# Four of the six levels of a delta layer's inverses multiply 64 of 128 columns

## The edit

In levels 1, 4, 5 and 6 the matmuls read as moving operand, and write, only the column blocks that are read afterwards: 64 columns as 32, 4, 2 and 1 blocks of 2, 16, 32 and 64. Levels 2 and 3 keep all 128 columns. The stationary operands, the number of matmuls, the waits and the copies stay as they were.

```diff
         cols = lambda t, n, odd: t.rearrange("p (g two n) -> p g two n", two=2, n=n)[:, :, odd, :]
+        half = lambda t, k, odd: t if k in (2, 3) else cols(t, 1 << k, odd)
...
                             for hd in range(AH):
-                                ins = mm(bank[:, A[s], hd * P:(hd + 1) * P], M[:, s, hd, :], XT[:, s, hd, :])
+                                ins = mm(half(bank[:, A[s], hd * P:(hd + 1) * P], k, 1), M[:, s, hd, :], half(XT[:, s, hd, :], k, 1))
                             ins.then_inc(s_["q_ready"], 1)
...
                             if l < NL - 1:
                                 for hd in range(AH):
-                                    mm(bank[:, A[s], hd * P:(hd + 1) * P], QT[:, s, hd, :], X[:, s, hd, :])
+                                    mm(half(bank[:, A[s], hd * P:(hd + 1) * P], k, 0), QT[:, s, hd, :], half(X[:, s, hd, :], k, 0))
                             for hd in range(AH):
-                                ins = mm(bank[:, C[s], hd * P:(hd + 1) * P], X[:, s, hd, :], QT[:, s, hd, :])
+                                ins = mm(half(bank[:, C[s], hd * P:(hd + 1) * P], k, 1), X[:, s, hd, :], half(QT[:, s, hd, :], k, 1))
                             ins.then_inc(s_["xx_ready"], 1)
```

## What the kernel has to compute

```python
def step(S, inp):
    q_t, k_t, v_t, b_t = inp
    kS = jnp.einsum('bhk,bhkv->bhv', k_t, S)
    delta = (v_t - kS) * b_t[..., None]
    S = S + jnp.einsum('bhk,bhv->bhkv', k_t, delta)
    o_t = jnp.einsum('bhk,bhkv->bhv', q_t, S)
    return (S, o_t)
```

## Baseline

| what | value |
|---|---|
| median of 3 runs | 2766.57 us (2764.6 to 2767.02) |
| the profiled execution | 2762.53 us, its span 2760.7 us |
| TensorE matmuls, share of the span | 2186.7 us, 79% |
| TensorE weight loads, beside them | 1352.8 us, 49% |
| VectorE | 1954.2 us, 71% |
| ScalarE | 1225.2 us, 44% |
| mean granted TensorE clock | 0.891 |

### Its profile

The page is one execution under the profiler, slowest core; times in us unless marked ns, Lnnn a source line. Parts: engine busy times, 40 slices in busy tenths (PEclk is TensorE's granted clock), DMA queues, the critical chain, the costliest instruction groups (busy, mean ns, idle before and its releaser), DMA issues. The chain is left out here.

```text
span 2760.7 us, 28088 instructions
## 1 busy us (share of the span) xinstructions
PE 2186.7 (79%) x9417; PEld 1352.8 (49%) x9417; DVE 1954.2 (71%) x2098; ACT 1225.2 (44%) x2049; POOL 882.6 (32%) x549
## 2 busy tenths in 40 slices
PE   3604879798897988979798882169989999899987
PEld 2303624343343433334343331158778887788876
DVE  6710158878889788888979894767668676686765
ACT  1002456555565655656655551433433334333332
POOL 0063036656565565666666571000000000000000
PEclk7856989899999999999999996579989999899998
DMA  7012233333232332333332224400000000000000
GB/s 260 0 26 76 89 131 116 116 99 121 102 137 102 107 127 88 136 115 109 127 112 106 103 105 101 124 12 12 19 1 19 0 19 8 11 19 0 15 12 5
DMA packets 110232, 206.21 MB, mean 75 GB/s; under 512 B 10489, under 2 KB 87476, under 8 KB 93153
## 3 DMA queue, kind: packets, MB, share of 16 engines
q1 hardware_dynamic: 104288, 195.90, 20.4%
q0 software_dynamic: 5888, 9.61, 1.8%
HBM read 181.72 MB, written 27.26 MB: 76 GB/s over the span
## 5 line engine op out<-in xcount | busy, mean ns | idle before, releaser
L400 POOL TENSOR_TENSOR m_h<-m_h,m_crow 128x1024 f32<-128x1024 f32 x256 | 596.5, 2352 | 481.7 <-DVE m_h L707 298.9
L714 DVE TENSOR_TENSOR_SCAN m_h<-m_dA,m_h 128x1024 f32<-128x1024 f32 x256 | 577.0, 2279 | 193.6 <-ACT m_dA L498 188.7
L644 PE MATMUL m_psY<-m_h,mc_ident 128*128 128x512 f32 x768 | 367.1, 615 | 59.7 <-DVE m_h L720 55.3
L498 ACT ACTIVATE m_dA<-m_delta,m_negA 128x510 f32<-128x510 f32 x512 | 329.8, 679 | 169.9 <-DVE m_h L714 168.7
L707 DVE TENSOR_TENSOR m_h<-m_brow,m_dx 128x2048 f32<-128x2048 f32 x128 | 336.2, 2626 | 3.0 <-PE m_psY L644 2.6
L613 PE MATMUL m_psF<-m_G,mc_wf 128*128 128x512 f32 x640 | 297.8, 612 | 12.4 <-ACT m_Z L509 12.4
L644 PEld LDWEIGHTS m_psY<-m_h,mc_ident 128*128 128x128 f32 x768 | 148.2, 195 | 255.3 <-issue 176.6
L1453 PE MATMUL a_bank<-a_XT,a_M 128*128 128x128 f32 x1536 | 207.7, 289 | 46.9 <-DVE a_XT L1778 46.2
L1628 ACT ACTIVATE a_QT<-a_bank 128x256 f32<-128x256 f32 x192 | 74.6, 389 | 346.4 <-PE a_bank L1453 346.4
L1453 PEld LDWEIGHTS a_bank<-a_XT,a_M 128*128 128x128 f32 x1536 | 193.0, 201 | 66.4 <-DVE a_XT L1778 49.3
L613 PEld LDWEIGHTS m_psF<-m_G,mc_wf 128*128 128x128 f32 x640 | 121.3, 195 | 186.7 <-issue 161.0
(11 more groups left out here) (315 smaller groups left out, 3192.2 us busy)
## 6 DMA issues: line engine op xcount, KB each, us to landing
m_brow<-bc_scratch SPq DMA_DIRECT2D x64, 1024.0 KB, 4.7
m_crow<-bc_scratch SPq DMA_DIRECT2D x64, 1024.0 KB, 4.6
cr_convw<-in_convw SPq DMA_DIRECT2D x1, 5120.0 KB, 21.2
e_w<-in_w SPq DMA_DIRECT2D x16, 256.0 KB, 2.9
slots_scratch<-r_zeros SPq DMA_DIRECT2D x1, 2560.0 KB, 9.7
e_xs<-slots_scratch SPq DMA_DIRECT2D x8, 320.0 KB, 5.0
rows_scratch<-e_ys POOLq DMA_DIRECT2D x8, 320.0 KB, 4.7
xrows<-in_x SPq DMA_DIRECT2D x4, 512.0 KB, 5.4
```

The lines of the kernel that those rows point to most:

```text
L400: pool.tensor_tensor(hs, hs, crow[:, g % 2, 2 * k:2 * k + 2, :], ALU.mult).then_inc(hc_done, 1)
L498: ins = act.activation(dA[:, e % 2, n, :, 1:], dr, ACT.Exp, scale=negA[:, r, k:k + 1])
L644: mm = pe.matmul(psY[:, c, :], lhsT=ident[:], rhs=turned(h[:, un % NB, n, :]), start=False, stop=un >= 14 and n == last - 1)
L714: dve.tensor_tensor_scan(hq, dA[:, k].rearrange("p n s l -> p (n s l)"), hq, 0.0, ALU.mult, ALU.add).then_inc(scan_done, 1)
```

## Measured

The edit cost 0.55% of the run time.

The changed kernel takes 2781.93 us (median of 6 runs, 2775.3 to 2783.33) against 2766.55 us before (2759.1 to 2767.02): a ratio of 1.0055, 95% interval 1.004 to 1.0071. It is slower by about 15 us.

The account below looks back on a forecast made before the run. TensorE was taken to bound the changed stretch, paced by instructions and their weight loads: nothing off the stream, 1 to 2 us from groups ending sooner, nothing for the clock, so 2,765 us, range 2,752 to 2,786.

Parts of the forecast that it names:

- The pace goes by instructions: Narrowed matmuls on TensorE: about 0.11 us an instruction at any width; nothing saved, against 156 us if columns set the pace.
- A shorter last instruction of a group: Ends of narrowed groups where TensorE then waits: under 0.08 us sooner, ten hand-offs a pair, counted as 1 to 2 us.
- The waits ahead of level 2: TensorE's 2.00 and 3.68 us waits: end with VectorE's update of XT behind its other work, whenever level one ended.
- the likeliest case: Whole kernel: time within 0.2% of before, chance 0.57.
- four microseconds of 32- and 4-column matmuls: Stretch of the kernel before with granted clock 1.00, set against 0.65 where level 2 followed the longer wait.
- the sum: Whole kernel: only the 1 to 2 us from groups ending sooner was counted, for 2,765 us.
- the shorter wait: The 2.00 us wait ahead of level 2, after which its 16 matmuls took 2.31 us; 3.78 after the longer.
- the rival: Thinner level one drops the clock at the 2.00 us wait: 1.5 plus about 1 us a pair, 2,786 us; slower: 0.23.

## Looking back

### Why the prediction was wrong

The main cause of the measured outcome, 2781.93 us against 2766.55, is the lower clock of TensorE at level 2 of the inverses in the first of a pair's two chunks of tokens. With 64 columns in level 1, the granted clock falls from 2.4 to 1.2 GHz about the end of the 2.05 us wait for VectorE behind it (in the stretch that follows the wait it is 1.00 in the kernel before, 0.54 in the changed one), and the sixteen first instructions of level 2, unchanged themselves, take 3.52 to 3.78 us in the pairs of the loop in place of 2.31. The part from level 2 to level 3 there grew by 12.7 us over seven pairs, of 14.9 us for the whole layer. With level 1 alone put back to 128 columns the kernel took 2766.84 us, a ratio of 1.000; with nothing but level 1 of the first chunk narrowed it took 2779.84 us, a ratio of 1.0036.

The Trainium skill ("TensorE: Matmul & The Clock Gate", section "What's actually happening") says that the array's clock is throttled by default and that activity releases it. The trace agrees: 128 columns in level 1 and a 2.00 us wait left it at 1.00, 64 columns and nearly the same wait did not.

The steps of the prediction, one by one:

- The pace goes by instructions, each with a load of 128x128 weights, and not by columns, so that halving columns frees nothing in the stream: right. Sixteen instructions of 64 columns took 1.90 us, where 128 take 1.95 and 32 take 1.87. With levels 4 to 6 alone narrowed the ratio was 1.000 (0.999 to 1.001), where columns that set the pace would have given it well below one. The Trainium skill ("TensorE: Matmul & The Clock Gate", section "LDWEIGHTS (loading the stationary operand)") puts a load at the number of weight columns over 1.2 GHz, 107 ns for 128. At the full granted clock the trace comes near it, with sixteen loads in 1.87 us, about 0.12 us each; at the lower one they take 3.49 us, 0.22 each, and there the measurement decides.
- A shorter last instruction of a group would be worth 1 to 2 us: right in kind, and nothing came of it in the end. With levels 4 to 6 alone narrowed, the part from level 4 to level 5 became 0.05 us shorter in either chunk (5.75 us in place of 5.80 in the first), 0.7 us over the eight pairs; the part from level 2 to level 3 of the second chunk lost about as much (8.21 against 8.15 in most pairs).
- The waits ahead of level 2 end with VectorE's own work and do not hang on level 1: right. In the first chunk the wait is 2.05 us after the change, 2.00 before. In the second it is 3.63 us in place of 3.68 in every other pair of the loop; in the others level 1 of that chunk ran partly at the lower clock, and the wait shrank to 0.65 to 0.78 us, yet from the start of level 1 to that of level 2 it stayed 9.54 us. The two rows are levels 1 and 2 of such a chunk in the changed kernel:

```profile
2245.76 2.24 PE L1454 MATMUL a_bank<-a_XT,a_M 128*128 128x64 f32 x16 [0.72 <-DVE a_XT L1779]
...
2255.30 3.47 PE L1454 MATMUL a_bank<-a_XT,a_M 128*128 128x128 f32 x16 [0.65 <-DVE a_XT L1779]
```

- The step that failed: thinner streaming was taken not to move the clock in the likeliest case, because the clock had stood at 1.00 through four microseconds of 32- and 4-column matmuls; the sum had nothing for the clock, and its fall at the shorter wait was only the rival, at 0.23 for anything slower. That evidence did not carry. Those matmuls had no wait among them or behind them, came behind 128- and 352-column work, and were parted by six instructions of 512 columns, in this row of the kernel before:

```profile
2341.84 2.74 PE L1453 MATMUL a_bank<-a_xT,lc_wqkv 128*128 128x512 f32 x6
```

  Behind the 64 columns of level 1 stands a wait of 2 us, and there the clock fell, which cost 12.7 us; with 128-column matmuls put into that wait it did not fall there. Even where the evidence was taken, the clock of the changed kernel fell right behind the 32-column matmuls in three of the six pairs of the loop, where it had stood at 1.00 before. Narrow levels ahead are not enough for that: with levels 4 to 6 alone narrowed, or level 1 alone, it fell there in none of the six. Two stretches of the changed kernel, the first with the 32-column matmuls, the second with the 512- and 4-column ones that follow; the number after the busy times is the granted clock:

```profile
2349.00:2353.00 4.00, 4.00 (x34) 3.70 (x32) 2.96 (x5) 2.32 (x7) 0.00 (x0) 1.00 0.19 57
2353.00:2359.00 6.00, 6.00 (x23) 3.46 (x23) 5.52 (x8) 3.28 (x8) 0.00 (x0) 0.72 0.00 0
```

- The rival itself, that thinner streaming in level 1 lets the clock fall at the shorter wait, was sized at 2.5 us a pair and 2,786 us: the mechanism was the one that acted, and its size was near. The part with level 2 grew by 12.7 / 7 = 1.8 us a pair, by 1.2 us in some pairs and 2.5 to 2.6 in others.

What stays open is where the clock falls next. When the wait was filled with eight 128-column matmuls, level 2 of the changed kernel was back at 2.30 us in all pairs, yet the time was 2776.91 us, a ratio of 1.0033; the same matmuls in the kernel before cost nothing that the runs show (0.9998). By the trace the loss then sat mostly at the boundaries between the pairs, from the last level of one to the first of the next, 25.2 to 25.9 us in five of seven against 23.4 to 23.8 before; the filled kernel before has some of that too (24.7 to 25.6 us), and gives over half of it back at level 2 of the second chunk. So the fall at level 2 is the cause of the loss as the changed kernel has it, but preventing it alone did not give the time back, and no run here shows the rule by which the low stretches move.

### What to carry to other kernels

Before cutting columns from matmuls, look at groups of fewer columns in the same trace: where 128, 32 and 4 columns take the same time an instruction, the weight loads set the pace and the cut brings nothing. Then look at the waits behind the narrowed groups and at the granted clock after them: work that seemed redundant can be what carries the clock over a wait, and the price is paid by the next group, which the change never touched. A stretch of narrow matmuls at full clock proves little unless what runs ahead of it, and the wait behind it, are the same.

### What was not expected of the hardware

- Runs of 64-column matmuls without a wait kept the full clock: the stretch from level 3 to the 32-column matmuls of the first chunk, 14 of its 25 us in narrow levels, shows 1.00 in the changed kernel.

```profile
2324.00:2349.00 25.00, 25.00 (x204) 23.61 (x203) 18.08 (x37) 6.99 (x15) 0.00 (x0) 1.00 0.04 12
```

- Pairs of the same work alternate. In the kernel before, the pairs of the loop take 115.9 to 116.1 us from level 1 to level 1; in the changed one 118.9, 116.9, 118.7, 116.8, 118.7 and 118.6 us follow each other, the part with level 2 taking 8.6 to 8.8 us in one and 7.4 in the next; only the last breaks the order, with a longer boundary behind it (25.2 us in place of 23.4). Why every second one was not tried.
- Reading and writing in runs of two f32 columns cost TensorE nearly nothing in this stream: 1.98 us for sixteen instructions of 128 columns against 1.95 in order.
